# Holding back the last eight query projections of the first attention layer in a four-layer graph network

**Profile.** How to read it: one execution, slowest core, us unless ns; L and a number is a source line. 1 busy time by engine, 2 the same in 40 slices (tenths; PEclk the granted TensorE clock), 3 DMA queues, 4 the chain that set the end, 5 groups by cost and what they waited for, 6 DMA issues and landing times. The chain is left out here.

```text
span 1011.1 us, 15050 instructions
## 1 busy us (share of the span) xinstructions
PE 804.5 (80%) x4576; PEld 528.2 (52%) x4576; DVE 701.8 (69%) x2231; ACT 342.1 (34%) x946; POOL 431.1 (43%) x434
## 2 busy tenths in 40 slices
PE   6979999999999999327877879973767677869872
PEld 5735555555555544116665667742655455545651
DVE  4688788788888861447888899945455688771863
ACT  0513423233233333200112223332644465531663
POOL 1410000000000037777777777528777777500245
PEclk9999999999999999658889999985778999987976
DMA  9676796877875133556788889823459966441012
GB/s 290 72 73 106 128 130 132 127 122 141 128 118 123 65 80 101 157 157 198 239 259 274 284 279 304 286 89 117 123 165 194 209 180 180 143 136 60 32 58 78
DMA packets 82241, 155.11 MB, mean 153 GB/s; under 512 B 17394, under 2 KB 46068, under 8 KB 82161
## 3 DMA queue, kind: packets, MB, share of 16 engines
q0 software_dynamic: 31120, 95.06, 44.9%
q1 hardware_dynamic: 51040, 59.10, 17.2%
HBM read 184.24 MB, written 34.73 MB: 217 GB/s over the span
## 5 line engine op out<-in xcount | busy, mean ns | idle before, releaser
L500 PE MATMUL ps<-s_region,s_adj 128*128 128x512 f16 x1024 | 244.3, 382 | 0.0
L1197 POOL DMA_INDIRECT s_region<-x,s_region x143 | 153.1, 1071 | 70.5 <-issue 44.0
L500 PEld LDWEIGHTS ps<-s_region,s_adj 128*128 128x128 fp8e4 x1024 | 98.2, 98 | 114.9 <-issue 20.0
L1197 POOL DMA_INDIRECT s_region<-rows,s_region x133 | 133.2, 1002 | 45.2 <-issue 41.7
L1558 PE MATMUL ps<-s_region,s_cf 128*128 128x256 f32 x350 | 95.7, 429 | 43.6 <-ACT s_region L1591 43.2
L293 POOL DMA_DIRECT2D s_adj<-in_adj_tiles x32 | 17.2, 539 | 261.8 <-PE ps L427 232.0
L1558 PEld LDWEIGHTS ps<-s_region,s_cf 128*128 128x128 f32 x350 | 71.9, 216 | 65.6 <-ACT s_region L1591 52.6
L1621 DVE CUSTOM_DVE_ANT_0 ps<-s_region 128x256 f32<-128x256 f32 x175 | 68.9, 457 | 51.6 <-DMA s_region<-x,s_region 39.9
L1591 ACT ACTIVATE s_region<-s_region 128x256 f32<-128x256 f32 x175 | 73.3, 495 | 1.0
L1799 POOL DMA_INDIRECT out_x<-s_region x32 | 31.2, 976 | 96.4 <-ACT s_region L1898 93.7
L1287 PE MATMUL ps<-s_region,s_cf 128*128 128x256 f32 x266 | 68.4, 411 | 0.0
(11 more groups left out here) (262 smaller groups left out, 1602.1 us busy)
## 6 DMA issues: line engine op xcount, KB each, us to landing
s_adj<-in_adj_tiles POOLq DMA_DIRECT2D x38, 512.0 KB, 8.8
rows<-s_region SPq DMA_DIRECT2D x32, 264.0 KB, 2.4
s_region<-in_xx SPq DMA_DIRECT2D x32, 256.0 KB, 5.6
rows<-s_region SPq DMA_DIRECT2D x32, 256.0 KB, 3.0
s_adj<-in_xT SPq DMA_DIRECT2D x4, 1024.0 KB, 9.4
x<-s_comb SPq DMA_DIRECT2D x32, 128.0 KB, 3.8
q<-s_weights SPq DMA_DIRECT2D x32, 128.0 KB, 4.2
s_region<-x SPq DMA_DIRECT2D x32, 128.0 KB, 2.4
```

The costliest lines, as they stand in the source:

```text
L500: mm = pe.matmul(BANK_A[a % 2], adj8[:, a, c, :], xp[:, c, :], start=(c == 0), stop=(c == T - 1))
L1197: pool.indirect_dma_start(out=out_ap, out_offset=None, in_=src, in_offset=bass.IndirectOffsetOnAxis(ap=idx, axis=0), bounds_check=last, oo ...
```

**Starting point.**

| what | value |
|---|---|
| measured, median of 3 | 1008.54 us |
| profiled execution, own time / span | 1012.91 us / 1011.1 us |
| TensorE matmul busy | 804.5 us (80%) |
| VectorE busy | 701.8 us (69%) |
| GpSimd busy | 431.1 us (43%) |
| ScalarE busy | 342.1 us (34%) |
| gathers from x2, line 1197 (143 of them) | 153.1 us busy, 1071 ns each |

**Task.**

```python
def _L1_gnn_ref(x, adj, WQ, WK, WV, we, be):      # 8 heads of 32
    ...
    attn = jnp.einsum('hqd,hkd->hqk', Q, K) * SCALING + energy
    attn = attn + jnp.where(adj > 0, 0.0, -jnp.inf)
    attn = jax.nn.softmax(attn, axis=-1)
    hard = (attn == jnp.max(attn, axis=-1, keepdims=True)).astype(jnp.float32) / HEADS
    out = jnp.einsum('hqk,hkd->hqd', hard, V)
    ...
def _L2_gnn_ref(X, adj, Wq, Wk, Wv, Wo, bo):      # one head of 256
    Q, K, V = X @ Wq.T, X @ Wk.T, X @ Wv.T
    scores = jnp.einsum('nd,md->nm', Q, K) * scale
    scores = jnp.where(adj == 0, -jnp.inf, scores)
    ...
x = _layernorm(x + _L0_gnn_ref(x, adj, ...), axis=-1)
x = _layernorm(x + _L1_gnn_ref(x, adj, ...), axis=-1)
x = _layernorm(x + _L2_gnn_ref(x, adj, ...), axis=-1)
x = _layernorm(x + _L3_gnn_ref(x, adj, ...), axis=-1)
```

**Change tried.** The change takes the projections of tiles 24 to 31 out of the loop over the tiles, on TensorE and on ScalarE, and puts them into a loop behind it. That means that x2 buffers are held longer, so there are seven instead of three: four lie in a seventh mask tile, which is cleared and loaded again like the other six. The x2 stores use four semaphores instead of three. The loop of SyncE keeps its order of stores.

```diff
-SPARED = 6
-SPARE1 = SPARED * N // 4
+SPARED = 7
+SPARE1 = (SPARED - 1) * N // 4
...
-        X_STORED = ("row_out", "x_out1", "x_out2")
+        X_STORED = ("row_out", "x_out1", "x_out2", "x_out3")
...
-            XB = 3
+            XB = 7
+            HELD = 4
...
+            x2b = [comb[:, D * k:D * k + D] for k in range(3)] + [spared[:, SPARE1 + D * k:SPARE1 + D * k + D] for k in range(XB - 3)]
...
                 for t in range(T + 2):
                     if t < T:
                         sp.wait_ge(S["x_ready"], t + 1)
-                        sp.dma_start(x2[t * P:(t + 1) * P, :], x2b[t % XB]).then_inc(S[X_OUT[t % XB]], 16)
+                        sp.dma_start(x2[t * P:(t + 1) * P, :], x2b[t % XB]).then_inc(S[x_out(t)], 16)
                     if t >= 2:
                         sp.wait_ge(S["q2_ready"], t - 1)
                         sp.dma_start(q2[(t - 2) * P:(t - 1) * P, :], qo[(t - 2) % QB]).then_inc(S["q_out%d" % ((t - 2) % QB)], 16)
...
-                for t in range(T + 4):
+                for t in range(T):
                     if t + 1 < T:
                         turn_own(t + 1)
-                    if 4 <= t != T - 1:
+                    if 4 <= t < T - HELD:
                         project(t - 4)
                     if t + 1 < T:
                         ask(t + 1)
-                    if t < T:
-                        total(t)
-                    if t == T - 1:
-                        project(t - 4)
-                    if 3 <= t < T + 3:
+                    total(t)
+                    if 3 <= t < T - HELD:
                         turn(t - 3)
+                for t in range(T - HELD - 4, T):
+                    project(t)
+                    if t + 1 < T:
+                        turn(t + 1)
...
                 own_turned(0)
-                for t in range(T + 4):
+                for t in range(T + 1):
                     if t + 1 < T:
                         own_turned(t + 1)
-                    if t % 2 and 3 <= t < T or t == T:
+                    if t % 2 and t >= 3 or t == T:
                         last = t - 2 if t == T else t - 3
                         root(last)
                         normalize(last)
                         normalize(last + 1)
-                    if t >= 4:
+                    if 4 <= t < T - HELD:
                         query2(t - 4)
-                    if 3 <= t < T + 3:
+                    if 3 <= t < T - HELD:
                         turned(t - 3)
+                for t in range(T - HELD - 4, T):
+                    query2(t)
+                    if t + 1 < T:
+                        turned(t + 1)
```

More of the change, by code:

```diff
@@ L1213, in first_layer @@
             lg = carve(RING1, SLOTS * H)
-            XB = 3
+            XB = 7
+            HELD = 4
             QB = 3
-            X_OUT = X_STORED
-            x2b = [comb[:, D * k:D * k + D] for k in range(XB)]
             turnt = comb[:, 3 * D:4 * D]
@@ L1242, in first_layer, with x_out @@
             spared = adj8[:, T - SPARED:T, :, :].rearrange("p t c i -> p (t c i)").bitcast(F32)
+            x2b = [comb[:, D * k:D * k + D] for k in range(3)] + [spared[:, SPARE1 + D * k:SPARE1 + D * k + D] for k in range(XB - 3)]
+            def x_out(t):
+                return X_STORED[t % len(X_STORED)]
             def ring_at(at, n):
@@ L1257, in sync @@
                         sp.dma_start(q2[(t - 2) * P:(t - 1) * P, :], qo[(t - 2) % QB]).then_inc(S["q_out%d" % ((t - 2) % QB)], 16)
-                for k in range(XB):
-                    sp.wait_ge(S[X_OUT[k]], 16 * len(range(k, T, XB)))
+                for k, name in enumerate(X_STORED):
+                    sp.wait_ge(S[name], 16 * len(range(k, T, len(X_STORED))))
                 for k in range(QB):
@@ L1349, in normalize @@
                     if t >= XB:
-                        act.wait_ge(S[X_OUT[t % XB]], 16 * (t // XB))
+                        act.wait_ge(S[x_out(t - XB)], 16 * ((t - XB) // len(X_STORED) + 1))
                         act.wait_ge(S["turned"], t - XB + 1)
```

**Outcome.** Change in run time: +1.0%.

The changed kernel takes 1020.1 us (median of 4 runs, 1016.76 to 1021.53) against 1009.17 us for the kernel before (4 runs, 1006.03 to 1010.23). The ratio is 1.0103, 95% interval [1.0074, 1.0133]: it is slower by about 11 us.

The account below looks back on a forecast made before the run. The prediction took GpSimd's gathers to set the time from the border of the two attention layers on. It summed 1008.5 + 11 (later first gather) + 1 (seventh mask load) = 1020.5 and predicted 1020 us, range 1014 to 1024.

Parts of the forecast that it names:

- GpSimd's gathers set the second layer's pace, so the start of the first one moves the end: From the border of the attention layers on: 143 gathers follow at 1.3 us each, so the layer ends as late as the first starts.
- The last normalize of the first attention layer ends 3 us earlier: End of the first attention layer: the last normalize ends near 669.3 instead of about 672.4, some 3 us earlier.
- Four rounds of 3.77 us before q2 of tile 28 can be stored: Behind the last normalize: four turn-copy-project-copy rounds from about 669.7, 14 to 15 us, put q2 of tile 28 at about 684.
- The 11 us forecast for the first gather: Start of the second layer: the first gather from x2 comes at about 687, some 11 us later than 675.74.
- VectorE's start keeps its distance from the first gather: Start of the second layer: the last projection moves by about as much as the first gather, some 11 us.
- About 1 us for the seventh mask load: GpSimd's queue: the seventh mask load adds about 1 us.
- The strongest rival of the forecast: SyncE's store order: x2 stores not behind held q2 stores, gathers start 3 us earlier, time about 1006 us; no separate chance given.

**Why the prediction was right.**

The main cause: the change leaves eight turn-project-copy rounds behind the first attention layer's last normalize, where the kernel before has four (tiles 28 to 31). There they have nothing to overlap with, and the second attention layer's start hangs on them in two ways: through the last x2 store, which GpSimd's gathers wait for, and through the last projection, which VectorE waits for. Each round takes 3.77 us. Four more of them are 15.09 us; the first q2 copy behind the last normalize came 1.49 us earlier (670.83 against 672.32), and 13.60 us remain. That is what VectorE's start moved (683.64 to 697.24); the first gather from x2 moved 13.73 us, since SyncE stores q2 of tile 28 ahead of x2 of tile 31 in its fixed order. With the same kernel and no extra tile held, the time was 1007.93 us against 1008.12 us before, with two 1016.5, with four 1020.1. The late store alone, put into the kernel before, gave 1019.94 us; putting the x2 stores first in the changed kernel gave nothing back (1022.64 us). In the kernel before, VectorE's start (line 851) and the layer's last gather read:

```profile
683.64 0.19 DVE L851 TENSOR_SCALAR s_absent<-s_region 128x32 int32<-128x32 int32 x1 [12.27 <-PE ps L1301]
...
877.98 1.00 POOL L1197 DMA_INDIRECT s_region<-x,s_region  x1 [2.56 <-issue]
```

The total came out as forecast (1020.1 us against 1020), in part by luck. In the two profiled executions the first gather from x2 moved by 13.73 us and not by 11, and the layer from there to its last gather, which was to take 1 us more for the seventh mask load, took 2.88 us less; the two errors nearly cancel (10.85 us against the forecast 12).

Point by point:

- **GpSimd's gathers set the second layer's pace, so the start of the first one moves the end.** Right. From the first to the last of the 143 gathers from x2 it was 202.24 us before (675.74 to 877.98) and 199.36 us after (689.47 to 888.83). The first started 13.73 us later, the last 10.85 us later, and the measured time moved by 10.9 us (the two profiled executions themselves lie 8.62 us apart). The 2.88 us less lie within the scatter of this stretch: it was 198.40 us with no extra tile held and 202.01 with two. In the kernel before, with nothing changed but the last x2 store moved behind the last q2 store, the first gather came 12.3 us later and the time was 1019.94 us. VectorE's start moved by only 3.8 us there, and its first score waited for gathered rows. That shows that the late store is enough for the whole loss.
- **The last normalize of the first attention layer ends 3 us earlier.** Right in size. Its last gather was 0.89 us later in the trace after (651.58 against 650.69), as it stands anywhere from 649.75 to 652.80 in the six traces; counted from it, the last normalize ended 19.36 instead of 21.74 us later, 2.4 us gained. In the changed kernel with all x2 stores issued ahead of the held q2 stores, GpSimd was idle for 21.06 instead of 24.05 us between the layers, 3.0 us gained.
- **Four rounds of 3.77 us before q2 of tile 28 can be stored.** Right, and to the number: from 670.83 (the copy of tile 24) to 685.92 (that of tile 28) it is 15.09 us, four times 3.77. The 11 us forecast for the first gather came out as 13.73 all the same, 12.84 when counted from the first layer's last gather (idle 36.89 against 24.05 us): the q2 copy of tile 28 ended at 686.30 and not at about 684, because the copy of tile 24 began 1.1 us later than forecast (670.83 against 669.7), the four rounds took the full 15.09 us, and the copy at their end takes another 0.38. TensorE was at the lower clock all this time (0.50 granted), as in the same stretch before; there the two transposes of a tile, which took 0.41 us at the higher clock, took 0.66. The Trainium skill, TensorE: Matmul & The Clock Gate, section "What's actually happening", says that the clock has two levels and is set by how busy the engine has been; the trace agrees on the two levels. How the clock follows the engine's activity it does not show: TensorE had waited 3.03 us for ScalarE just before the first transposes that took 0.66, 1.37 us in the kernel before, and in the stretch 684 to 697.3 the clock stayed at 0.50 with TensorE busy for 10.09 of 13.30 us.
- **VectorE's start keeps its distance from the first gather.** Right: 7.77 us after (689.47 to 697.24), 7.90 before. But the step took it that VectorE's start then does not matter, and that holds only just. VectorE's first score, at 714.25, was released by ScalarE's last copy of the one-hot tables, which hang on VectorE's start; the first tile's last gather had ended at 712.70 and its rows had yet to land. In the kernel before with the last x2 store moved, a first score that waited for rows came 1.39 us behind the end of that gather; by that the rows were there at about 714.1 here, an estimate. So the two ways were level.
- **About 1 us for the seventh mask load.** Right for GpSimd's queue, where a mask load takes 0.61 us and 0.30 us of idle stand before it; not seen in the time: the kernel that has the seventh tile and holds back no extra projection was at 0.9997 [0.9977, 1.0016] of the time before.
- **The strongest rival of the forecast: if the x2 stores do not stand behind the held q2 stores, the time is about 1006 us.** Its condition did not hold, so it did not touch the forecast, but its price was wrong by some 17 us. With the x2 stores put first and everything else as changed, the kernel took 1022.64 us. The forecast had treated the store order as the only wait. There is a second one of equal length behind it: the ring holds the gathered rows of three tiles, the 32nd gather from x2 needs the sum of the first tile, and that sum waits for VectorE, which starts behind the last projection. The 32nd gather is where both ways meet. The gathers' starts and the time before the last column are those of one profiled execution of each kernel, the last column is the median of all its runs:

| kernel | first gather | 32nd gather | profiled execution, us | median, us |
|---|---|---|---|---|
| changed, no extra tile held | 674.40 | 718.83 | 1003.75 | 1007.93 |
| before | 675.74 | 720.97 | 1012.91 | 1008.12 |
| changed, two tiles held | 683.78 | 728.85 | 1019.12 | 1016.5 |
| before, last x2 store late | 688.07 | 732.34 | 1021.45 | 1019.94 |
| changed | 689.47 | 734.76 | 1021.53 | 1020.1 |
| changed, x2 stores first | 674.62 | 734.80 | 1022.47 | 1022.64 |

The order of the times is that of the 32nd gather, not of the first. The mark does not resolve small differences: the first two kernels lie 0.2 us apart in the median, 2.1 in the mark and 9.2 in the executions that were profiled. With the change the sum of the first tile was in use at 731.15, 3.6 us before that gather, so it was ready in time but not by much:

```profile
697.24 0.26 DVE L851 TENSOR_SCALAR s_absent<-s_region 128x32 int32<-128x32 int32 x1 [27.36 <-PE ps L1304]
...
714.25 0.43 DVE L1629 CUSTOM_DVE_ANT_0 ps<-s_region 128x256 f32<-128x256 f32 x1 [10.40 <-ACT s_region L881]
...
731.15 0.16 DVE L1661 RECIPROCAL s_stat<-s_stat 128x1 f32<-128x1 f32 x1 [1.21 <-PE ps L1566]
...
734.76 0.99 POOL L1197 DMA_INDIRECT s_region<-x,s_region  x1 [0.30 <-issue]
```

Putting only the x2 stores first brings the first gather forward by 15 us and leaves the 32nd where it was. What stays open is the price of the second way alone, with the first tile's rows in the ring on time and the ring large enough; no run took the ring away as a limit.

**What to carry to other kernels.**

Work that is moved off an engine's busy rounds to behind them must not stand in front of the next stage: look for everything that the next stage waits for, also for what an unrelated queue sends in a fixed order, and count what remains of the moved work as latency, at the speed that it has alone. When a wait is priced, look for the next one behind it before you say what its removal gives; here a first gather that started 15 us earlier gave nothing, since a ring of three tiles only led to the next wait. And one mark further down the stage (here the first gather that needs a place given back) sorts the variants better than the stage's first instruction.

**What was not expected of the hardware.**

One gather from x2 in each trace took four to five times as long as the others, at the moment of VectorE's long one-hot comparison (line 859). In the changed kernel:

```profile
697.28 1.00 POOL L1197 DMA_INDIRECT s_region<-x,s_region  x1 [0.31 <-issue]
...
698.29 4.43 DVE L859 TENSOR_TENSOR s_comb<-s_rank,s_cf 128x4096 fp8e4<-128x4096 f32 x1
...
698.58 5.01 POOL L1197 DMA_INDIRECT s_region<-x,s_region  x1 [0.30 <-issue]
...
702.63 1.22 DVE L859 TENSOR_TENSOR s_listf<-s_region,s_cf 128x1024 bf16<-128x1024 f32 x1
...
703.89 0.99 POOL L1197 DMA_INDIRECT s_region<-x,s_region  x1 [0.30 <-issue]
```

The gathers around it take 1.00 us, and this one, issued 0.29 us after VectorE's instruction, took 5.01 and ended 0.87 us after it. In all six traces such a gather ended 0.86 to 0.88 us after that comparison, whether it began 0.26 us into it (before: 5.03 us long) or 1.17 us (with only the last x2 store moved: 4.13 us long). So GpSimd did not get on with a gather while the long comparison ran, and 3.1 to 4.0 us of its queue were lost. The second, shorter comparison of the same line (128x1024, at 702.63 for 1.22 us) did not hold it up: the gather ended at 703.59 while that one still ran. The Trainium skill, SBUF — State Buffer, section "Who interferes with whom", says that VectorE instructions with two SBUF inputs contend with GpSimd's reads; the trace agrees for the long comparison, as line 859 compares two tensors in SBUF and the gather beside it took 4.01 us longer than its neighbours; for the short one, which also has two inputs in SBUF, no wait is seen.
